# A new order of stages for a fused two-layer graph kernel

### What does this kernel compute?

```python
# layer 0: dot-product attention over edges, residual, layer norm
q = x.reshape(n, 8, 32).transpose(1, 0, 2) * SCALE     # k from x2, vv from v likewise
scores = where(adj > 0, einsum('hnd,hmd->hnm', q, k), NEG_FILL)
x = _layernorm(x + einsum('hnm,hmd->hnd', softmax(scores), vv))
# layer 1: additive attention over the same edges, elu, residual, layer norm
h = (x @ W_w.T + W_b).reshape(n, 8, 32)
e = leaky_relu(s_src[:, None, :] + s_dst[None, :, :], 0.2)
e = where(adj == 0, -1e9, e)                            # softmax over neighbours
x = _layernorm(x + elu(einsum('ijh,jhd->ihd', softmax(e), h)))
```

### What does the change do?

The assumed times in the list and the constants of the ranks get other values. Load, `x` and store stages get longer lags, `queries`, `sums` and `gather` slightly longer durations; `AHEAD`, `FORESIGHT` and `LATER` are new. (`AHEAD` is how many groups early the listing stages rank; a positive `LATER` makes a stage yield, a negative one brings it forward. A `FORESIGHT` of 0.157 makes one unit of rank equal to 6.4 us of chain.) Every instruction stays; only its place in its engine's list can move.

```diff
-AHEAD = 1.19
+AHEAD = 0.26
-FORESIGHT = 0.154
+FORESIGHT = 0.157
-LATER = {("diagonal", 1): -10.0, ("gather", 0): 1.0, ("scan", 0): -10.0, ("score", 0): -0.5, ("sums", 0): 2.5, ("weigh", 0): 18.9,
-         ("weigh", 1): 0.0, "copy_norm": 6.0, "copy_w": -5.0, "count": 20.0, "evac": 5.0, "filled": 1.0, "flags": -5.0, "half": -1.0,
-         "left_1": 0.5, "norm": 1.1, "normed": 10.0, "prefix": 0.0, "prod": 2.0, "queries": 6.0, "refine": 1.0, "rows": 20.3,
-         "select": -2.0, "sign": -5.0, "spread": -5.0, "sum_w": 20.0, "turn_norm": 1.5, "turn_pens": -15.0}
+LATER = {("diagonal", 1): 20.0, ("fill", 0): -20.0, ("gather", 0): 2.0, ("score", 0): 0.0, ("sums", 1): 0.0, ("weigh", 0): 19.6,
+         ("weigh", 1): -20.0, "check": 5.0, "choose": 20.0, "copy_norm": 20.0, "copy_w": -20.0, "evac": 5.0, "find_big": 20.0,
+         "flags": -20.0, "guess": 5.0, "left_1": 2.0, "mean_v": -10.0, "norm_b": 20.0, "normed": 15.0, "prefix": -5.0, "queries": 1.0,
+         "refine": 10.0, "rows": 20.3, "select": -15.0, "sum_w": 5.0, "sums": 10.0, "turn_pens": -15.0, "turn_src": 5.0}
...
-            put("SP", 0.5, rank, ("load", k), ..., lag=5.0)
+            put("SP", 0.5, rank, ("load", k), ..., lag=9.2 if k == 2 else 5.2)
...
-            put("POOL", 1.25, 100 * layer + turn, ("gather", layer, q), *after, lag=2.0 if layer else 3.1)
+            put("POOL", 1.26, 100 * layer + turn, ("gather", layer, q), *after, lag=2.0 if layer else 3.1)
...
-                put("PE", 0.45 * some_sels(0, g, c0, m), rank, ("queries", g, i), ...)
+                put("PE", 0.47 * some_sels(0, g, c0, m), rank, ("queries", g, i), ...)
...
-            put("PE", 0.52 * some_sels(layer, turn, c0, m), rank - 0.1, ("sums", layer, turn, i), ...)
+            put("PE", 0.55 * some_sels(layer, turn, c0, m), rank - 0.1, ("sums", layer, turn, i), ...)
...
-            put("SP", 0.5, rank - 2, ("store", k), ("evac", k), lag=2.2)
+            put("SP", 0.5, rank - 2, ("store", k), ("evac", k), lag=4.0)
...
-        put("SP", ..., ("x", g), ..., lag=5.0 if g > 1 else (10.0, 12.0)[g])
+        put("SP", ..., ("x", g), ..., lag=7.0 if g > 1 else (10.0, 12.0)[g])
```

More of the change, by code:

```diff
@@ L376, in list_stages @@
             big = plan.order[k] == BIG_TILE
-            put("SP", 0.5, rank, ("load", k), ("sign", k - 2) if k >= 2 else None, lag=5.0)
+            put("SP", 0.5, rank, ("load", k), ("sign", k - 2) if k >= 2 else None, lag=9.2 if k == 2 else 5.2)
             put("ACT", 2.5, rank - 0.2, ("sign", k), ("load", k), last_rows(k - 2) if k >= 2 else None)
@@ L425, in edge_stages @@
             for i, (c0, m) in enumerate(plan.batches[0, g]):
-                put("PE", 0.45 * some_sels(0, g, c0, m), rank, ("queries", g, i), ("left_2", g), ("move", g), scored(b0 + i - 2) if b0 + i >= 2 else None)
+                put("PE", 0.47 * some_sels(0, g, c0, m), rank, ("queries", g, i), ("left_2", g), ("move", g), scored(b0 + i - 2) if b0 + i >= 2 else None)
             for i in range(0, nb, 2):
@@ L461, in edge_stages @@
                 put("PE", 0.6, rank - 0.2, ("fill", layer, k), ("diagonal", layer, k), ("copy_mean", layer), free)
-            put("PE", 0.52 * some_sels(layer, turn, c0, m), rank - 0.1, ("sums", layer, turn, i), ("weigh", layer, turn, i), turned(layer, plan.qs[layer][turn] + c0 + m - 1), *[("fill", layer, k) for k in firsts])
+            put("PE", 0.55 * some_sels(layer, turn, c0, m), rank - 0.1, ("sums", layer, turn, i), ("weigh", layer, turn, i), turned(layer, plan.qs[layer][turn] + c0 + m - 1), *[("fill", layer, k) for k in firsts])
     def tile_stages(layer, k, rank):
@@ L496, in all_stages @@
     for g in range(NG):
-        put("SP", 0.5 if g > 1 else 0.0, g - 1.0 if g > 1 else 0.0, ("x", g), ("load", max(plan.k0[g] + len(GROUPS[g]) - 1, 5)) if g > 1 else None, lag=5.0 if g > 1 else (10.0, 12.0)[g])
+        put("SP", 0.5 if g > 1 else 0.0, g - 1.0 if g > 1 else 0.0, ("x", g), ("load", max(plan.k0[g] + len(GROUPS[g]) - 1, 5)) if g > 1 else None, lag=7.0 if g > 1 else (10.0, 12.0)[g])
     for j in range(4):
```

### What did one profiled run look like?

The page is one execution under the profiler, slowest core; times in us unless marked ns, Lnnn a source line. Parts: engine busy times, 40 slices in busy tenths (PEclk is TensorE's granted clock), DMA queues, the critical chain, the costliest instruction groups (busy, mean ns, idle before and its releaser), DMA issues. The chain is left out here.

```text
span 376.8 us, 5192 instructions
## 1 busy us (share of the span) xinstructions
PE 238.3 (63%) x1282; PEld 168.2 (45%) x1282; DVE 267.0 (71%) x760; ACT 173.5 (46%) x473; POOL 220.6 (59%) x354
## 2 busy tenths in 40 slices
PE   0095886665867778778786997302555176868780
PEld 0174654434645555555563664201344153636450
DVE  2997898599698999689963768566170367575782
ACT  4533777364545674675454255000200237544565
POOL 8454775547847767587777522774777275755000
PEclk9998597656878699899999899655859578758695
DMA  7957738664956926355545001342434143534001
GB/s 286 393 111 310 257 118 282 228 212 137 375 200 175 359 91 197 102 158 144 135 123 133 27 17 44 89 105 64 114 104 110 38 131 85 159 83 117 28 30 61
DMA packets 23709, 55.89 MB, mean 148 GB/s; under 512 B 6267, under 2 KB 14587, under 8 KB 21627
## 3 DMA queue, kind: packets, MB, share of 16 engines
q0 software_dynamic: 9392, 29.74, 27.9%
q1 hardware_dynamic: 14283, 25.77, 19.2%
HBM read 51.17 MB, written 4.33 MB: 147 GB/s over the span
## 5 line engine op out<-in xcount | busy, mean ns | idle before, releaser
L1206 POOL DMA_INDIRECT e_ring<-table,e_col_i x73 | 70.5, 965 | 40.2 <-issue 20.8
L1206 POOL DMA_INDIRECT e_ring<-in_kv,e_col_i x73 | 71.4, 977 | 29.4 <-issue 19.2
L1604 PE MATMUL e_po<-e_weighted,e_sel_edges 128*128 128x264 f32 x178 | 53.1, 440 | 8.3 <-DVE e_weighted L1923 6.1
L1312 ACT ACTIVATE e_search<-e_search 128x2048 bf16<-128x2048 int32 x16 | 39.9, 2493 | 13.9 <-DMA e_search<-in_adj 7.3
L1604 PEld LDWEIGHTS e_po<-e_weighted,e_sel_edges 128*128 128x128 f32 x178 | 36.4, 218 | 16.9 <-DVE e_weighted L1923 8.4
L1591 PE MATMUL e_po<-e_mean_row,e_diagonal 128*128 128x264 f32 x64 | 24.4, 471 | 26.9 <-DVE e_y L1650 17.2
L1552 PE MATMUL e_pq<-e_left,e_sel_rows 128*128 128x256 bf16 x164 | 38.5, 331 | 0.0
L1348 ACT ACTIVATE e_diagonal<-e_ident,e_filled 128x128 f32<-128x128 f32 x32 | 12.7, 401 | 48.5 <-DVE e_y L1650 28.5
L1552 PE MATMUL e_pq<-e_xres,e_sel_rows 128*128 128x256 bf16 x82 | 27.0, 329 | 11.3 <-DVE e_prod L1820 6.7
L1648 DVE RECIPROCAL e_rden<-e_po 128x8 f32<-128x8 f32 x32 | 6.6, 206 | 37.8 <-remote 18.4
L1604 PE MATMUL e_po<-e_left,e_search 128*128 128x264 f32 x92 | 29.5, 480 | 2.6 <-DVE e_left L1923 2.6
(11 more groups left out here) (240 smaller groups left out, 599.4 us busy)
## 6 DMA issues: line engine op xcount, KB each, us to landing
e_search<-in_adj SPq DMA_DIRECT2D x16, 1024.0 KB
table<-e_hx SPq DMA_DIRECT2D x16, 136.0 KB
e_ring<-in_kv SPq DMA_DIRECT2D x1, 2112.0 KB, 13.5
out<-e_prod SPq DMA_DIRECT2D x16, 128.0 KB
e_ring<-in_kv,e_col_i POOLq DMA_INDIRECT x73
e_ring<-table,e_col_i POOLq DMA_INDIRECT x73
e_xres<-in_x SPq DMA_DIRECT2D x2, 384.0 KB, 10.4
e_xres<-in_x SPq DMA_DIRECT2D x1, 512.0 KB, 5.9
```

What stands on the lines that cost most here:

```text
L1206: nc.gpsimd.indirect_dma_start(out=rings[layer][:, q % RING[layer], :], out_offset=None, in_=kv if layer == 0 else table, in_offset=bass.I ...
L1312: nc.scalar.activation(val_signs[:, k % 2, :], adj_tile[:, k % 2, :], ACT.Sign, accum_out=signs[:, k:k + 1]).then_inc(s("sgn_ready"), 1)
L1604: last = nc.tensor.matmul(po[n % 2][:, 0:CV], selection(layer, u, 1)[:, 0, :], weighted[plan.weighed_into(b)][:, j * CV:(j + 1) * CV], sta ...
```

### How fast was the old version?

| | |
|---|---|
| median of 3 runs | 375.68 us (373.83 to 377.93) |
| profiled execution, its own time | 378.41 us |
| span of its profile | 376.8 us |
| TensorE busy | 238.3 us (63%) |
| VectorE (DVE) busy | 267.0 us (71%) |
| ScalarE (ACT) busy | 173.5 us (46%) |
| GpSimd (POOL) busy | 220.6 us (59%) |
| mean granted TensorE clock | 0.803 |

### What happened to the run time?

The edit cost 0.79% of the run time.

In the first series, with 26 runs of each kernel, the new order has a median of 379.63 us (377.03 to 386.23) and the old one 379.69 us (373.83 to 387.79). The ratio after to before is 1.0079, with a 95% interval of 1.0040 to 1.0117. The ratio compares only the runs within 1.5% of their own kernel's fastest, and as the old order's fastest run is 373.83 us and the new one's 377.03 us, that keeps 11 of the old order's 26 runs and 22 of the new one's. This is how it can say 0.8% slower while the medians are equal; the means of all 26 runs, 379.74 us old and 380.29 us new, are only 0.15% apart. So the 0.8% is not shown to be a loss of every execution. In a second series (13 runs of the new order, 29 of the old) the ratio was 0.9944 (0.9901 to 0.9988).

A forecast was written before the change was run, and what follows sets the result against it. Layer 0 was taken as bounded by VectorE, layer 1 as paced by 73 gathers (91 us). From 375.7 us, 2 us off for each layer and 1 us back for the tail gave 372.7, so 373 us, range 364 to 381 us.

The forecast's parts named there:

- Layer 0, 2 us saved: 20 to 180 us, bounded by VectorE with at most 22 us idle: searching rows moves slightly against weighing, 2 us saved.
- Layer 1, 2 us saved by weighing first and choosing last: GpSimd's gather pauses of 4.32 and 7.01 us, behind the turning of scores: scores turned somewhat sooner, 2 us saved.
- The silent 9.4 us before the big tile's reciprocal, not counted on: Layer 1, part of VectorE's 14.72 us stand before that reciprocal: 9.4 us without known releaser, no removal expected from the order.
- The tail, 1 us given back: End of the kernel: the second norm and the refining, now put off, may cost 1 us.
- The stated way to the other side: Yielding norms, projections and copies delay the last table store; layer 1's first gather starts 4 us later, ending at 380 us.

### Why was the prediction wrong, and where it was right?

The main cause of the measured outcome, as far as the runs show it, is that the change is two changes of opposite sign. With the new order in layer 0 alone (layer 1's stages in their old sequence) the kernel took 0.9884 of the old time (0.9809 to 0.9958), 377.15 us beside 381.12 us; with the new order in layer 1 alone it took 1.0055 (1.0006 to 1.0104), 382.85 us. Both together gave 0.9944 in that series. The gain in layer 0 is clear of noise. The loss in layer 1 is barely so, and it does not explain the 1.0079 of the first series, where both parts together were there too: the medians of 26 runs each were 379.63 and 379.69 us, and what is left of the two parts is smaller than the scatter from run to run.

**Layer 0, 2 us saved: right in mechanism, and if anything too small.** The forecast was that VectorE's idle 22 us between 20 and 180 us would shrink a little. VectorE did 141.2 us of work there, not 137.6 us, and the first gather of layer 1 started at 233.75 us, not 236.22 us, 2.5 us sooner. Three more kernels with this order of layer 0 and small edits behind it started it at 233.62, 234.85 and 232.55 us. In three longer executions (spans of 382 to 384 us) the new order started it at 237.14 and 235.94 us and the old one at 237.97 us, so one execution's start says little by itself. By the times, the new order of layer 0 saved 1.2%, 4.4 us (1.6 to 7.3 us).

**Layer 1, 2 us saved by weighing first and choosing last: this step failed.** The sign was wrong: with only layer 1's stages in the new order the kernel took 0.55% longer, 2.1 us (0.2 to 4.0 us). In that kernel weighing came first; the choosing kept its old place, so what choosing last does by itself was not tried. The forecast took the pauses of GpSimd to be set by when VectorE gets to the scores. The first two pauses hardly moved (4.32 and 7.01 us before, 4.01 and 7.12 us after). A later one, which the forecast did not look at, grew from 3.11 to 6.59 us, and there the lead fell from 2.93 us to 0.13 us. The weighing did come first and TensorE's sums did end sooner (325.06 us, 328.47 us before), but the norm that waits for them was released at 329.96 us, hardly sooner than before (330.88 us). The following scores stand behind it, and the new order also puts 1.0 us of refining between the two, so they started at 331.94 us, where it had been 331.82 us. With only these scores moved ahead of that norm, TensorE had turned them by 325.78 us, and GpSimd still went on only at 331.44 us; the time did not move (ratio to the kernel before 0.9958, and 0.9944 for the changed kernel in the same series). So sooner work there buys little, because its signal does not arrive sooner.

**The silent 9.4 us before the big tile's reciprocal, not counted on: right, and the most important row of the profile.** The forecast left it without a cause. It goes with the gather stream: with 4 gathers fewer in it, the reciprocal came 13.8 us after the tile's first matmul, not 19.1 us; with no gather beside it, 10.4 us, which is 0.11 us after the last matmul. Each of these is one execution. The shorter stream left the time where it was (1.0003 of the kernel before, 0.9954 to 1.0051), as GpSimd then pauses sooner. Whether TensorE's signal is held, or the matmul's write itself completes late, the rows do not tell. The Trainium skill (Perfetto Trace Analysis, the section Tensor Engine Instruction (MATMUL, LD_WEIGHTS)) states that the profile's end of a matmul is an estimate, and that the write's acknowledgement and the travel of its signal come after it and are not shown; that leaves room for both. The rows here put 9.4 us into that unseen part at the big tile, and 16.6 us at the first tile in another execution.

**The tail, 1 us given back: not seen.** From the last gather's start to the span's end it is 32.5 us in both kernels (344.33 to 376.8, 344.41 to 376.9).

**The sum.** It was 375.7 - 2 - 2 + 1 = 372.7 us, 0.8% under the old time. With layer 1's measured loss of 2.1 us in place of its 2 us saved, and nothing for the tail, it is 375.8 us, no change. The start of the sum, 375.7 us, was the median of 3 runs; 26 runs of the same kernel gave 379.69 us, so 4 us of the distance from 373 us to the measured 379.63 us lies there and not in any step. The stated way to the other side, a later first gather, did not happen.

**What stays open** is where layer 1 loses its 0.55%. The one longer pause is read from one execution of each kernel. Four more executions with the new sequence in layer 1 (the changed kernel again, layer 0 old, the shortened stream, no stream at the big tile) had it 6.4 to 6.7 us long, but one with the old sequence had it 5.84 us long, not 3.11 us, and in that execution layer 1 as a whole was no shorter (145.8 us from first gather to end, beside 144.8 and 146.0 us with the new sequence). In the two executions first profiled it had been 140.6 us with the old sequence and 143.2 us with the new. So the pause is a likely part of the loss and not a shown one.

### What carries over to other kernels?

A retuned order can hold a gain and a loss that nearly cancel; crossing the old and new order part by part (here layer by layer) can find both with two kernels, where timing the whole shows nothing. The parts are as small as the scatter, so each needs many runs: here the gain rests on 6 runs and the loss on 12. Before a priority list is tuned on assumed times, see whether the waits it wants to shorten end with the work or with something else: a wait that goes on for microseconds after its producer's last row has ended was hardly moved here by putting the work 3.4 us earlier (the release came 0.9 us sooner). Look at what else stops just ahead of its end.

### What did the runs show of the hardware?

While GpSimd issued one indirect gather each 1.25 us, waits for TensorE's matmuls ended up to 9.4 us after the matmul's last row in the kernels before and after, and 16.6 us after it in another execution of the changed kernel (263.16 to 279.74 us). With the gathers held back, the big tile's wait ended 0.11 us after its last matmul. At the big tile the wait ended 4.9 to 5.1 us after the start of the stream's last gather in three kernels; elsewhere it was 4.7 and 2.9 us (the first and the big tile of that other execution), 3.3 us (tile 7 of the kernel after) and 0.6 us (tile 7 of the kernel before), so there is no fixed delay. VectorE sees it too, on its own results: in the kernel before, an instruction that waits only for the one ahead of it on VectorE started 3.8 us after that one had ended. Timeline of the kernel before:

```profile
250.84 0.22 DVE L1971 TENSOR_REDUCE e_bad_sum<-e_pj 1x1 f32<-1x80 f32 x1
...
254.84 0.14 DVE L1973 TENSOR_SCALAR needed<-e_bad_sum 1x1 int32<-1x1 f32 x1 [3.77 <-remote]
```

GpSimd streams here as well, and its last gather before the pause had started at 254.22 us, 0.6 us before. The profile puts such waits down to "remote", a releaser that it does not know. It is not every wait: in the same stretch of the kernel before, the norm of the first tile was released 0.1 us after its last matmul (267.95 to 268.06 us), amid the stream. In the other execution of the changed kernel (span 381.9 us) it was this norm that stood 20.84 us, and the big tile's only 7.64 us. What decides which wait is caught was not tried, nor whether it is GpSimd's issuing or the gathers' transfers that matter.
